# Decoder layer on 8 cores: x rows signalled by pairs of heads, six gate-up chunks decoded during self-attention, fourth unit rounded by ScalarE

### What does this kernel compute?

```python
# x, ctx: (16, 256, 512); per batch, in float32
x = layernorm(x + gated_attention(x, Wqg, Wkv, Wo, ls_iaw, ls_hws))   # 16 heads, dk 64, dv 128
#   q, k, v l2-normed; attn = relu(1 - r*(1 - q k^T))**2; out = tanh_norm(attn v) * tanh(silu(gate)) * exp(ls_hws); out @ Wo
x = layernorm(x + gamma * cross_attention(x, ctx, ctx))
#   the 256 rows are channels, 8 heads x 32; softmax over the 512 columns of ctx; keys = values = ctx
gate_up = x @ dequant_fp4(gate_up_packed, gate_up_scales)             # 512 -> 2 x 1408
h = silu(gate) * up
y = h @ dequant_fp4(down_packed, down_scales)                          # 1408 -> 512
x = layernorm(x + y / sqrt(mean(y*y) + 1e-6))
```

### Which lines change?

- The twelve copies that stack a unit of x are issued in two halves, heads 0 and 1 first, each with a semaphore of its own; the scores of heads 0 and 1 wait for the first half only, and slot 8 waits for the second.
- The decoded gate-up weights are split in two halves by input group. The first has 11264 bytes per partition of new memory ("early"), its packed words go to the memory of ctx; the second stays in "w0" and "stage". Chunks 0 and 1 are decoded in the step with index 6, chunks 2 to 5 in that with index 7, chunks 6 and 7 and the six down chunks in slots 25, 28, 44, 49, 54, 59, 64 and 70.
- The packed down words are loaded before x is stacked, to a part of "w0"; their scales are loaded where both were before.
- In the fourth unit the high part of the weights is written by ScalarE, by a second exponential from the same bank, as in the other units; VectorE's cast is gone.

```diff
--- before.py
+++ after.py
@@ -63,7 +63,8 @@
         self.banks = [stack.enter_context(nc.psum_tensor(f"bank{i}", [P, 512], F32)) for i in range(8)]
 
         sizes = dict(x_parts=8192, w0=24576, w1=24576, wo=16384, stage=12288, raw=4096, squares=4096, qk=4096, v=8192,
-                     gate=8192, scores=16384, out=8192, out_t=4096, ctx=8192, stacks=16384)
+                     gate=8192, scores=16384, out=8192, out_t=4096, ctx=8192, stacks=16384,
+                     early=11264)
         self.regions = {k: stack.enter_context(nc.sbuf_tensor("r_" + k, [P, n // 4], F32)) for k, n in sizes.items()}
 
     def view(self, region, shape, dt=F32, at=0):
@@ -940,14 +941,16 @@
         self.gate_up_packed, self.gate_up_scales = gate_up_packed, gate_up_scales
         self.down_packed, self.down_scales = down_packed, down_scales
         self.KT, self.J, self.I, self.D = KT, J, I, D
-        self.gu_pk = mem.view("stage", [P, KT, words], I32)
-        self.dn_pk = mem.view("out", [P, J, down_words], I32)
-        self.gu_words = mem.view("stage", [P, KT, I], U16)
-        self.dn_words = mem.view("out", [P, J, D // 2], U16)
+        AHEAD = self.AHEAD = KT // 2
+
+        self.gu_pk = [mem.view(region, [P, AHEAD, words], I32) for region in ("ctx", "stage")]
+        self.dn_pk = mem.view("w0", [P, J, down_words], I32, at=2 * 2 * AHEAD * I)
+        self.gu_words = [mem.view(region, [P, AHEAD, I], U16) for region in ("ctx", "stage")]
+        self.dn_words = mem.view("w0", [P, J, D // 2], U16, at=2 * 2 * AHEAD * I)
         self.gu_scale = mem.sb("gu_scale", [P, 2, J, KT])
         self.gu_sc = mem.view("scores", [P, 2 * J * P], F16)[0:KT]
         self.dn_scale = mem.view("wo", [P, J, D], F16)
-        self.w_gu = mem.view("w0", [P, 2, KT, I], F16)
+        self.w_gu = [mem.view(region, [P, 2, AHEAD, I], F16) for region in ("early", "w0")]
         self.w_dn = mem.view("w1", [P, 2, J, D], F16)
 
         self.CHUNK = self.GROUPS * D
@@ -973,15 +976,18 @@
     def load_scales(self, sp):
         sp.dma_start(self.gu_sc, self.gate_up_scales).then_inc(self.s_sld, 16)
 
-    def load_gate_up(self, sp):
+    def load_gate_up(self, sp, part):
+        groups = slice(part * self.AHEAD, (part + 1) * self.AHEAD)
         for half in range(2):
-            sp.dma_start(self.gu_pk[half * P // 2:(half + 1) * P // 2], self.gate_up_packed.rearrange("g b c -> b g c")
-                         ).then_inc(self.s_gpk, 16)
+            sp.dma_start(self.gu_pk[part][half * P // 2:(half + 1) * P // 2],
+                         self.gate_up_packed[groups].rearrange("g b c -> b g c")).then_inc(self.s_gpk, 16)
 
     def load_down(self, sp):
         for half in range(2):
             sp.dma_start(self.dn_pk[half * P // 2:(half + 1) * P // 2], self.down_packed.rearrange("j b c -> b j c")
                          ).then_inc(self.s_dpk, 16)
+
+    def load_down_scales(self, sp):
         sp.dma_start(self.dn_scale, self.down_scales.rearrange("(a j) o -> a j o", a=1).broadcast_to([P, self.J, self.D])
                      ).then_inc(self.s_dsc, 16)
 
@@ -1018,8 +1024,9 @@
 
         kind, a, b = self.CHUNKS[chunk]
         if kind == "gu":
-            value = self.w_gu[:, b, a, :]
-            return value, [(b, self.gu_words[:, a, :], value)]
+            part, g = divmod(a, self.AHEAD)
+            value = self.w_gu[part][:, b, g, :]
+            return value, [(b, self.gu_words[part][:, g, :], value)]
         value = self.w_dn[:, HI, a:b, :]
         rows = value.rearrange("p j (e c) -> p j e c", e=2)
         return value.rearrange("p j o -> p (j o)"), [(e, self.dn_words[:, a:b, :], rows[:, :, e, :]) for e in range(2)]
@@ -1032,7 +1039,8 @@
         if stage == self.VALUE:
             if chunk == 0:
                 eng.wait_ge(self.s_shift, 1)
-                eng.wait_ge(self.s_gpk, 32)
+            if chunk < self.GU_CHUNKS and chunk % (2 * self.AHEAD) == 0:
+                eng.wait_ge(self.s_gpk, 32 * (chunk // (2 * self.AHEAD) + 1))
             if t == 0:
                 eng.wait_ge(self.s_dpk, 32)
             for byte, words, rows in parts:
@@ -1122,7 +1130,8 @@
              mem.view("gate", [P, HU, L], F16), mem.view("gate", [P, HU, L], F16, at=4096)]
     stk_c = mem.view("stacks", [P, UNITS, HU, L], F16)
     X_ROWS, C_ROWS = (HI, HI, LO), (HI, LO, HI)
-    STACKED = 16 * len(X_ROWS) * HU
+    PAIR_STACKED = 16 * len(X_ROWS) * HU // 2
+    STACKED = 2 * PAIR_STACKED
     vT = sb("vT", [P, UNITS, LT - LTS, HU, P])
     vT_hi = sb("vT_hi", [P, UNITS, LTS, HU, DQ], F16)
     vT_lo = sb("vT_lo", [P, UNITS, LTS, HU, DQ], F16)
@@ -1148,7 +1157,8 @@
     s_cst = sem("constants")
     s_pkz, s_pk = sem("pick_zeroed"), sem("pick_made")
     s_cin = sems("ctx_loaded")
-    s_stkc, s_stkx = sems("ctx_stacked", UNITS), sems("x_stacked", UNITS)
+    s_stkc = sems("ctx_stacked", UNITS)
+    s_stkx = [sems(f"x_stacked{u}_pair", 2) for u in range(UNITS)]
     s_mrow = sems("maxima_row_loaded")
     s_chi, s_clo = sem("ctx_high"), sem("ctx_parts_ready")
     s_xhi, s_xlo = sem("x_high"), sem("x_parts_ready")
@@ -1163,8 +1173,6 @@
     s_vre, s_rst, s_x2 = sem("variance_guarded"), sem("row_rsqrt"), sem("x2_ready")
 
 
-    ROUNDED_BY_VECTOR = 3
-    s_whi = sem("weights_high")
 
     def has(u):
         return 0 <= u < UNITS
@@ -1222,16 +1230,17 @@
         def stack(u, parts, ready, stk, rows, stacked):
 
             sp.wait_ge(ready, u + 1)
-            for g, part in enumerate(rows):
-                for h in range(HU):
-                    sp.dma_start(stk[g * DQ:(g + 1) * DQ, h, :],
-                                 parts[h * DQ:(h + 1) * DQ, u % 2, part, :]).then_inc(stacked[u], 16)
+            for pair in range(2):
+                for g, part in enumerate(rows):
+                    for h in (2 * pair, 2 * pair + 1):
+                        sp.dma_start(stk[g * DQ:(g + 1) * DQ, h, :],
+                                     parts[h * DQ:(h + 1) * DQ, u % 2, part, :]).then_inc(stacked[pair], 16)
 
         def stack_ctx(u):
-            stack(u, c_parts, s_clo, stk_c[:, u], C_ROWS, s_stkc)
+            stack(u, c_parts, s_clo, stk_c[:, u], C_ROWS, 2 * [s_stkc[u]])
 
         def stack_x(u):
-            stack(u, x_parts, s_xlo, stk_x[u], X_ROWS, s_stkx)
+            stack(u, x_parts, s_xlo, stk_x[u], X_ROWS, s_stkx[u])
 
         def maxima_row(u):
             sp.wait_ge(s_m16, u + 1)
@@ -1252,9 +1261,11 @@
             h, qt = divmod(j, LT)
             if j == 0:
                 pe.wait_ge(s_stkc[u], STACKED)
-                pe.wait_ge(s_stkx[u], STACKED)
+                pe.wait_ge(s_stkx[u][0], PAIR_STACKED)
                 if u == 0:
                     pe.wait_ge(before.s_silu, before.TT * before.S)
+            if j == PAIR:
+                pe.wait_ge(s_stkx[u][1], PAIR_STACKED)
             after(pe, s_mx, SLOTS * u + j - 1)
             nc.tensor.matmul(score[j % 2][:], stk_x[u][0:KS, h, qt * P:(qt + 1) * P], stk_c[0:KS, u, h, :],
                              start=True, stop=True).then_inc(s_sc, 1)
@@ -1352,7 +1363,8 @@
         def x_high(u):
             act.wait_ge(before.s_x1, u + 1)
             if u >= 2:
-                act.wait_ge(s_stkx[u - 2], STACKED)
+                for pair in range(2):
+                    act.wait_ge(s_stkx[u - 2][pair], PAIR_STACKED)
             nc.scalar.activation(x_parts[:, u % 2, HI, :], x_unit(u), ACT.Copy).then_inc(s_xhi, 1)
 
         def copy_values(u):
@@ -1375,8 +1387,7 @@
                 after(act, s_wd, (PAIR - LTS - 1) * (2 * u + j // PAIR - 1) + used)
             act.wait_ge(s_scT, SLOTS * u + j + 1)
             if lt < LTS:
-                if u < ROUNDED_BY_VECTOR:
-                    nc.scalar.activation(w_hi[:, ring(h, lt), :], scoreT[j % 2][:], ACT.Exp, scale=SCALE)
+                nc.scalar.activation(w_hi[:, ring(h, lt), :], scoreT[j % 2][:], ACT.Exp, scale=SCALE)
             nc.scalar.activation(wgt[:, h % 2, lt, :], scoreT[j % 2][:], ACT.Exp, scale=SCALE).then_inc(s_exp, 1)
 
         def step(s, slots):
@@ -1409,7 +1420,8 @@
                     after(act, s_inv, u)
                     if u == 0:
 
-                        act.wait_ge(s_stkx[UNITS - 1], STACKED)
+                        for pair in range(2):
+                            act.wait_ge(s_stkx[UNITS - 1][pair], PAIR_STACKED)
                     nc.scalar.activation(wide, inverse[:].unsqueeze(3).broadcast_to([P, LT, HU, DQ]),
                                          ACT.Copy).then_inc(s_wide, 1)
                 decode_at(ON_SCALAR, act, s, i)
@@ -1451,8 +1463,6 @@
             h, lt = tile(j)
             n = ring(h, lt)
             pool.wait_ge(s_exp, SLOTS * u + j + 1)
-            if u >= ROUNDED_BY_VECTOR:
-                pool.wait_ge(s_whi, HU * LTS * (u - ROUNDED_BY_VECTOR) + TILES // 2 * (h // 2) + n + 1)
             nc.gpsimd.tensor_tensor(w_lo[:, n, :], wgt[:, h % 2, lt, :], w_hi[:, n, :],
                                     ALU.subtract).then_inc(s_wlo, 1)
 
@@ -1482,11 +1492,6 @@
```

(35 more changed lines are left out.)

### Where does the old version spend its time?

The page is one execution under the profiler, slowest core; times in us unless marked ns, Lnnn a source line. Parts: engine busy times, 40 slices in busy tenths (PEclk is TensorE's granted clock), DMA queues, the critical chain, the costliest instruction groups (busy, mean ns, idle before and its releaser), DMA issues.

```text
span 483.9 us, 7384 instructions; the slowest of 8 cores (479.8 to 483.9 us)
## 1 busy us (share of the span) xinstructions
PE 403.7 (83%) x2448; PEld 219.8 (45%) x2448; DVE 348.3 (72%) x732; ACT 290.0 (60%) x622; POOL 220.2 (46%) x248
## 2 busy tenths in 40 slices
PE   1589996999999999999966683598797888999871
PEld 1134553555555455555644230134243545767440
DVE  0756577788778966757664679488899386878973
ACT  1665967668496764748362114286687677667561
POOL 9033336333343443434340205153686775757762
PEclk9998998999999999999985896799898999999997
DMA  7644232441404312005001000151000000000001
GB/s 175 208 141 109 67 107 78 132 121 28 136 35 152 81 64 76 1 6 114 1 14 50 3 0 1 51 150 47 1 0 2 0 1 1 1 1 0 24 24 43
DMA packets 15666, 27.20 MB, mean 56 GB/s; under 512 B 2824, under 2 KB 7304, under 8 KB 15500
## 3 DMA queue, kind: packets, MB, share of 16 engines
q1 hardware_dynamic: 15628, 26.72, 19.3%
HBM read 22.50 MB, written 1.05 MB: 49 GB/s over the span
## 4 chain that ended last, share of the span: by engine, by line
PE 51%; DVE 27%; ACT 7%; issue 6%; POOL 5%; DMA 3%; SPq 0%; POOLq 0%; ACTq 0%; DVEq 0%
PE bank L333 19%; PE bank L413 6%; PE bank L378 5%; PE bank L1679 4%; DVE c_mx L1483 3%; DVE r_w L697 3%; PE bank L1690 3%; PE bank L1286 3%; PE bank L1259 2%; PE bank L364 2%; DVE r_w L1039 2%; DMA r_out<-in_ls_hws 2%; PE bank L398 2%; DVE r_w L1048 1%; PE bank L1277 1%
## 5 line engine op out<-in xcount | busy, mean ns | idle before, releaser
L333 PE MATMUL bank<-r_w,r_x_parts 128*128 128x512 f16 x576 | 138.2, 391 | 4.8 <-DVE r_w L697 4.8
L333 PEld LDWEIGHTS bank<-r_w,r_x_parts 128*128 128x128 f16 x576 | 55.4, 100 | 70.2 <-issue 8.2
L1456 POOL TENSOR_TENSOR r_v<-r_scores,r_v 128x512 f16<-128x512 f32 x32 | 40.7, 1281 | 38.0 <-ACT r_scores L1380 29.1
L1483 DVE TENSOR_REDUCE c_mx<-bank 128x1 f32<-128x512 f32 x64 | 41.4, 682 | 17.5 <-PE bank L1259 17.1
L1679 PE MATMUL bank<-r_ctx,r_w 128*128 128x256 f16 x352 | 45.6, 272 | 7.0 <-DVE r_wo L1850 4.1
L413 PE MATMUL bank<-r_wo,r_out_t 128*128 128x512 f16 x192 | 45.6, 387 | 0.8 <-DVE r_out_t L716 0.8
L697 DVE SCALAR_TENSOR_TENSOR r_w<-r_stage,r_w 128x256 f16<-128x256 f32 x64 | 35.1, 604 | 14.9 <-ACT r_w L489 14.9
L1679 PEld LDWEIGHTS bank<-r_ctx,r_w 128*128 128x128 f16 x352 | 33.1, 98 | 24.5 <-issue 10.3
L633 POOL TENSOR_TENSOR a_rno<-a_ssq,a_neg_half 128x8 f32<-128x8 f32 x16 | 26.2, 1640 | 38.0 <-DVE a_ssq L725 37.6
L1380 ACT ACTIVATE r_scores<-bank 128x512 f32<-128x512 f32 x64 | 37.1, 594 | 8.6 <-PE bank L1277 8.2
L652 POOL TENSOR_TENSOR a_ari<-a_ass,a_neg_half 128x4 f32<-128x4 f32 x16 | 18.5, 1153 | 49.1 <-DVE a_ass L755 49.1
(11 more groups left out here) (170 smaller groups left out, 830.1 us busy)
## 6 DMA issues: line engine op xcount, KB each, us to landing
r_stage<-in_w_qg SPq DMA_DIRECT2D x16, 384.0 KB, 3.7
r_stage<-in_w_kv SPq DMA_DIRECT2D x16, 384.0 KB, 4.0
r_stage<-in_w_o SPq DMA_DIRECT2D x16, 256.0 KB, 2.8
r_stacks<-r_ctx SPq DMA_DIRECT2D x48, 32.0 KB, 1.9
r_stage<-in_gate_up_packed SPq DMA_DIRECT2D x2, 704.0 KB, 7.6
r_wo<-in_down_scales SPq DMA_DIRECT2D x1, 1408.0 KB, 13.7
xs<-in_x SPq DMA_DIRECT2D x2, 512.0 KB, 7.4
r_ctx<-in_ctx SPq DMA_DIRECT2D x4, 256.0 KB, 5.0
```

Source lines behind the costliest of these rows:

```text
L333: ins = nc.tensor.matmul(pp[t][:], xT[a][:, kt, b * T + t * P:b * T + (t + 1) * P], w[k % 2][:, c, kt, kind * 512:(kind + 1) * 512], start ...
L1456: nc.gpsimd.tensor_tensor(w_lo[:, n, :], wgt[:, h % 2, lt, :], w_hi[:, n, :], ALU.subtract).then_inc(s_wlo, 1)
L1483: nc.vector.tensor_reduce(mx[:, u % 2, j:j + 1], score[j % 2][:], AXX, ALU.max, negate=True).then_inc(s_mx, 1)
```

### How fast was the old version?

| | us |
|---|---|
| median of 3 runs | 489.69 |
| lowest, highest | 485.01, 491.89 |
| profiled execution | 485.64 |
| its span | 483.9 |

### Did it help?

The kernel now needs 0.85% more time.

The changed kernel takes 489.62 us (median of 20 runs) against 485.37 for the kernel before, measured beside it: a ratio of 1.0085, 95% interval 1.0067 to 1.0103. It is slower by 0.85%, where 480.5 was forecast. That forecast was a gain of 9.2 us taken off 489.69, the median of three executions of the kernel before; beside the changed kernel its median of twenty is 485.37, so the level of the forecast was 4.3 us too high from the start, and that 489.62 is near 489.69 is a coincidence. Some executions of either kernel are disturbed (up to 537 us); the ratio leaves them out.

What follows compares the result with a forecast made beforehand. Between 202 and 400 us, TensorE's waits and VectorE's load were to yield 3.8 + 2.0 + 3.0 + 1.5 + 0.5 - 0.5 = 10.3 us, cut to 9.2 for the next limit: 489.69 to 480.5 us, range 474 to 487.

Steps and rivals of the forecast that it cites:

- The early decodes: From 210 to 230 us, five or six gate-up decodes on idle VectorE should cost almost nothing; 0.5 us charged.
- The stacking in two halves: Scores start after the first six copies: 3.8 us gained before the third unit's scores, 2.0 before the first unit's.
- The decodes taken out of the third unit: Cross attention, 310 to 330 us: 7.5 us less VectorE work, TensorE idle only 2.75 us, so 3 us gained.
- One down chunk fewer: From 340 to 370 us, where VectorE is busy nearly throughout, one down chunk fewer gains 1.5 us.
- Rounding by ScalarE: Fourth unit's eight casts move from VectorE to ScalarE, 0.6 us each, idle 6.35 of 20 us from 370: 0.5 gained.
- strongest way to a slower kernel: Late packed words in step 7 delay attention 4 us, eight exponentials add 4.8, GpSimd offsets gains: 492; slower over 2%, 0.02.

### Why was the prediction wrong?

The main cause of the measured outcome is where the down chunks stand in VectorE's program. With their six slots put back as before and all else changed the kernel took 478.3 us, against 485.2 before and 489.6 changed: the rest of the change gains 6.9 us and the new slots cost 11.3. Five of the six new slots alone made the kernel before slower by 6.3 us (491.5).

The prediction also started from 489.69 us, the median of three executions, where twenty gave 485.37. Its gain of 9.2 us, taken from there, would have been 476.2; the rest of the change without the new slots reached 478.3.

- **The early decodes cost next to nothing: right.** The prediction charged 0.5 us. The first normalized rows of x come at 246.3 us in the median core, 246.4 before, although VectorE does 18.57 instead of 14.54 us of work in the 20 us from 210; TensorE is busy for all of them.
- **The stacking in two halves: right, and nearly right in size.** The prediction gave 2.0 us for the first unit and 3.8 for the third. The lead is 3.1 us at the first maxima and grows by 3.4, to 6.5, at the third unit's first; this is read from the traces, no run had the halves alone. The scores of the third unit start at 303.88 us, 5.0 us after the first copy was issued, instead of 9.7 us after it, when they waited for all twelve.
- **The decodes taken out of the third unit: too much.** It gave them 3.0 us, more than the 2.75 us for which TensorE was idle there by its own count; over that unit the lead grows from 6.5 to 7.1. A limit that the prediction did not see stood there: the row of maxima of the second unit is loaded by the same queue behind 24 copies of 0.62 us each. Its DMA is issued at 314.10 us, and TensorE waits 2.89 us for it, until 315.90.
- **"One down chunk fewer" from 340 to 370 us, worth 1.5: this is the step that failed.** It counted chunks over a stretch of 30 us and not what stands between one maximum and the next. It gave no price to the new places of the chunks that stay. The eight maxima of slots 48 to 55 share VectorE with the end of the first unit. Before, the decode in slot 55 came behind the eighth; the change put one chunk in slot 49 and one in 54, ahead of it. TensorE may be only two scores ahead of the maxima, so it waited (3.21 and 2.09 us in the slowest core): those eight maxima took 17.4 us instead of 8.6, and a lead of 7.1 us became a lag of 1.7. The more decoding and scaling stood among them, the longer they took: 1.2 us of it with 8.6 us for the maxima (before, and with all six slots put back), 5.9 with 14.3 (second down chunk in slot 53), 7.7 with 16.0 (in slot 49, the other five as before), 8.2 with 17.4 (changed). One chunk moved from slot 55 to 49, with the other five where they had been, cost 7.4 us by itself (485.7 against 478.3); the core in the middle of the eight lost 3 to 5 of these, the slowest, which makes the time, all.
- **Rounding by ScalarE, 0.5 gained: this failed too, it is wrong in sign with these slots.** With VectorE's rounding put back and the new slots kept, the kernel took 485.8 us, so it costs 3.8 there; with both put back it took 479.7, against 478.3 with the slots alone, a difference that the intervals do not resolve. The prediction's strongest way to a slower kernel, 492 us, had named ScalarE's eight exponentials and GpSimd, but with late packed words as its first cause, which did not come about, and no chance of its own. It did not name the places of the down chunks.

Two things make a badly placed chunk cost more than its 1.5 us of passes. The first is GpSimd. A pass over 1024 columns takes 0.43 us alone and 1.26 or 2.23 while GpSimd rounds; the four passes in slot 49 took 5.0 us, and the six down chunks with their scaling 27.8 us of VectorE in the changed kernel, 23.7 before and 23.8 with the slots back (medians of the cores' sums). The maxima between them keep their 0.68 us. The Trainium skill, page "SBUF — State Buffer", section "Who interferes with whom", says that such VectorE passes and GpSimd take turns on one shared pair of ports for whole instructions, while a reduction on this chip stays out of it; the trace agrees, with 2.23 against 0.43 for the pass and 0.68 for the maximum. This is not the whole cause: with the chunk moved from slot 49 to 53 its two later passes took 0.43 us each again, its decode and scaling 4.0 instead of 6.3, but the chunk and the decode of the next one still stood ahead of the eighth maximum. The core in the middle ended 1.7 us earlier (483.3 against 485.0 over the executions), and the time stayed at 489.1.

The second is TensorE's clock. After the idle stretches it falls to its half level, 1.2 GHz: from 330 to 350 us TensorE was busy for 14.29 of 20 us on the slowest core of the changed kernel, and the granted clock there was 0.83. From 300 to 400 us the granted clock is 0.91 to 0.95 on the cores before, 0.83 to 0.91 changed and 0.93 to 0.95 with the slots back. In the profiled run of the changed kernel seven cores spend part of the stretch from 380 to 390 us at half clock and one, core 6, does not, although TensorE waits alike on it (0.72 and 2.15 us just before, on the slowest core too). Core 6 ends at 480.7 us, the others at 483.3 to 488.0, and its exponentials 5 to 9 of the fourth unit take 8.7 us, on the others 11.9 to 13.1. Read so, that half-clock stretch is worth 3 to 4 us on seven cores. It is absent on all eight with VectorE's rounding back, where the same five exponentials take 8.2 us. With only the last two down chunks put back it was long on one core alone: a clock of 0.60 there from 380 to 390 us, 13.2 us for the exponentials, and an end at 485.5 us, against 480.6 to 482.9 on the others. In the changed kernel TensorE waited, just ahead of the stretch, 2.15 us for a scaling that stands behind two doubled exponentials on ScalarE, and 1.25 us at the same place with VectorE's rounding. That this longer wait is what brought the clock down was read from the traces and not tried, and it cannot be the whole reason, since core 6 waited as long and kept its clock. The loss over the eight maxima is another matter: it was over before that stretch began, and they took 17.3 or 17.4 us on every core, at a clock of 0.74 from 330 to 350 us as at 0.83.

What stays open is how the cost of the slots in the kernel's time divides between the passes' own time, GpSimd's share and the clock. The clock's part differs from core to core, and the two groups of slots did not add up: the first four put back gave 6.3 us, the last two 1.5, both 11.3.

### What carries over to other kernels?

Work that fills gaps is placed by the interval between two links of the chain, not by the busy share of a stretch: one chunk moved by six slots cost 7.4 us while the number of chunks was the same. Before such a sum is made, the time that it starts from should be a median of more than three executions: here three gave 489.7 and twenty 485.4. A change that brings both a lead and new places should be timed with the places of before as well; here that one line turned 489.6 into 478.3 us. Ask of each place what GpSimd does then, and what the wait does to TensorE's clock afterwards.

### What did the runs show of the hardware?

- A VectorE pass in 16 bits over 1024 columns, 0.43 us alone, took up to 2.23 us beside GpSimd; scaling a chunk, 1.22 alone, up to 3.14; the maximum of a 128x512 score bank never more than 0.69.
- Copies of 32 KB are issued on one queue every 0.62 us, 24 of them in 15 us, so a load of 4 KB behind them was late by 2.9 us for TensorE.
- The time of eight cores is that of the slowest, and it can move otherwise than that of the core in the middle: with one chunk in slot 49 instead of 55 it rose by 7.4 us, the core in the middle by 3 to 5. One profile overstates such things: with the second chunk in slot 53 the profiled cores had a median 4.0 us below the changed kernel's, all executions one of 1.7.
